# Last group of a four-layer graph network: values computed between queries and keys, odd tiles normalised on VectorE, a new order for the last passes

## The edit

All of it acts where a group is the last one (the places that the ORDER table gains belong to passes that issue nothing for other groups).

- The value products of layer 3 are issued between those of queries and keys, into psA; ScalarE copies them out between queries and keys.
- Tiles 1 and 3 of the four layer norms' scaling go to VectorE, tiles 0 and 2 stay on ScalarE.
- The bn_stats of the inner layer norm follow each half of the projection's sum.
- The TAIL table has new places, and the counts of spins are others.

The diff (the table's lines after; those before are cut to the ones that moved most):

```diff
 ORDER: ("A", "normalise_x", 0, (0, 1456, 0, 0)) -> (0, 1456, 1390, 0)
        ("B", "normalise_y", 0, (0, 782, 0, 0)) -> (0, 782, 790, 0)
        ("C", "normalise", 1, (0, 913, 0, 0)) -> (0, 913, 890, 0)
        ("C", "normalise", 2, (0, 1521, 0, 0)) -> (0, 1521, 1500, 0)
 TAIL = [
...
-    ("stats_x", 0, 0, (0, 0, 9, 5)), ("normalise_x", 0, 0, (0, 16, 0, 0)), ("stats_y", 0, 1, (0, 0, 0, 1)),
-    ("softmax", 0, 1, (0, 7, 1, 0)), ("softmax", 1, 1, (0, 10, 5, 0)), ("turn_probs", 0, 1, (8, 13, 0, 0)),
-    ("attend", 0, 1, (12, 0, 0, 0)), ("divide", 0, 1, (0, 0, 11, 0)), ("turn_y", 0, 0, (14, 18, 14, 0)),
-    ("mix1", 0, 0, (19, 0, 20, 11)), ("residual1", 0, 0, (0, 0, 21, 0)), ("turn_y", 1, 0, (21, 26, 25, 0)),
-    ("softmax", 0, 0, (0, 35, 28, 0)), ("softmax", 1, 0, (0, 36, 29, 0)), ("turn_probs", 0, 0, (34, 37, 0, 0)),
-    ("attend", 0, 0, (35, 0, 0, 0)), ("divide", 0, 0, (0, 0, 32, 0)), ("stats", 1, 2, (0, 0, 0, 3)),
-    ("mix3", 0, 2, (11, 0, 0, 0)), ("elu", 0, 2, (0, 15, 10, 6)), ("stats", 2, 2, (0, 0, 12, 7)),
-    ("normalise", 2, 2, (0, 19, 0, 0)), ("turn_c", 0, 1, (13, 17, 13, 0)), ("project", 0, 1, (15, 0, 15, 9)),
-    ("stats", 0, 1, (0, 0, 16, 10)), ("residual2", 0, 1, (0, 0, 17, 0)), ("stats", 1, 1, (0, 0, 19, 12)),
-    ("turn_c", 1, 1, (20, 24, 24, 0)), ("products_s", 0, 1, (0, 0, 23, 0)), ("normalise", 1, 1, (0, 23, 0, 0)),
-    ("products_s2", 0, 1, (22, 0, 0, 0)), ("logits3", 0, 1, (0, 0, 26, 0)), ("products_h", 0, 1, (27, 31, 0, 0)),
-    ("softmax3", 0, 1, (0, 32, 27, 0)), ("turn_att", 0, 1, (32, 33, 0, 0)), ("mix3", 0, 1, (33, 0, 0, 0)),
-    ("elu", 0, 1, (0, 34, 30, 15)), ("stats", 2, 1, (0, 0, 31, 16)), ("normalise", 2, 1, (0, 39, 0, 0)),
...
+    ("gate_r", 2, 0, (2, 6, 2, 5)), ("gate_z", 2, 0, (3, 7, 3, 0)), ("gate_w", 2, 0, (4, 0, 0, 0)),
+    ("gate_v", 2, 0, (6, 10, 0, 0)), ("update", 2, 0, (0, 0, 6, 0)), ("turn_h", 2, 0, (9, 0, 9, 0)),
+    ("stats_x", 0, 0, (0, 0, 10, 6)), ("normalise_x", 0, 0, (0, 17, 12, 0)), ("stats_y", 0, 1, (0, 0, 0, 1)),
+    ("product_q", 0, 1, (0, 0, 0, 4)), ("product_k", 0, 1, (0, 1, 0, 0)), ("product_v", 0, 1, (0, 2, 0, 0)),
+    ("softmax", 0, 1, (0, 8, 1, 0)), ("softmax", 1, 1, (0, 9, 4, 0)), ("turn_probs", 0, 1, (8, 14, 0, 0)),
+    ("attend", 0, 1, (12, 0, 0, 0)), ("divide", 0, 1, (0, 0, 11, 0)), ("turn_y", 0, 0, (14, 18, 15, 0)),
+    ("products_t", 0, 0, (16, 20, 0, 0)), ("products_v", 0, 0, (18, 22, 0, 0)), ("relate", 0, 0, (19, 23, 20, 0)),
+    ("mix1", 0, 0, (20, 0, 22, 11)), ("residual1", 0, 0, (0, 0, 25, 0)), ("turn_y", 1, 0, (22, 26, 28, 0)),
+    ("stats_y", 0, 0, (0, 0, 26, 13)), ("product_q", 0, 0, (23, 28, 0, 14)), ("product_k", 0, 0, (24, 29, 0, 0)),
+    ("normalise_y", 0, 0, (0, 25, 27, 0)), ("product_v", 0, 0, (11, 13, 0, 0)), ("scores", 0, 0, (27, 0, 0, 0)),
+    ("scores", 1, 0, (28, 0, 0, 0)), ("scores", 2, 0, (29, 0, 0, 0)), ("scores", 3, 0, (30, 0, 0, 0)),
+    ("softmax", 0, 0, (0, 31, 32, 0)), ("softmax", 1, 0, (0, 34, 33, 0)), ("turn_probs", 0, 0, (32, 35, 0, 0)),
+    ("attend", 0, 0, (34, 0, 0, 0)), ("divide", 0, 0, (0, 0, 35, 0)), ("stats", 1, 2, (0, 0, 0, 3)),
+    ("turn_c", 1, 2, (0, 4, 0, 0)), ("products_s2", 0, 2, (5, 0, 0, 0)), ("logits3", 0, 2, (0, 0, 5, 0)),
+    ("products_h", 0, 2, (7, 11, 0, 0)), ("softmax3", 0, 2, (0, 12, 7, 0)), ("turn_att", 0, 2, (10, 15, 0, 0)),
+    ("mix3", 0, 2, (13, 0, 0, 0)), ("elu", 0, 2, (0, 16, 14, 7)), ("stats", 2, 2, (0, 0, 16, 8)),
+    ("normalise", 2, 2, (0, 21, 8, 0)), ("turn_c", 0, 1, (15, 19, 17, 0)), ("project", 0, 1, (17, 0, 18, 9)),
+    ("stats", 0, 1, (0, 0, 19, 10)), ("residual2", 0, 1, (0, 0, 21, 0)), ("stats", 1, 1, (0, 0, 23, 12)),
+    ("turn_c", 1, 1, (21, 27, 30, 0)), ("normalise", 1, 1, (0, 24, 13, 0)), ("products_s", 0, 1, (0, 0, 29, 0)),
+    ("products_s2", 0, 1, (25, 0, 0, 0)), ("logits3", 0, 1, (0, 0, 31, 0)), ("products_h", 0, 1, (31, 32, 0, 0)),
+    ("softmax3", 0, 1, (0, 33, 34, 0)), ("turn_att", 0, 1, (33, 36, 0, 0)), ("mix3", 0, 1, (35, 0, 0, 0)),
+    ("elu", 0, 1, (0, 37, 36, 15)), ("stats", 2, 1, (0, 0, 38, 16)), ("normalise", 2, 1, (0, 39, 24, 0)),
+    ("turn_c", 0, 0, (36, 38, 37, 0)), ("project", 0, 0, (37, 0, 39, 17)), ("stats", 0, 0, (0, 0, 40, 18)),
...
 # wait for tile t: an odd tile of the last group is signalled by VectorE
+        def wait_tile(eng, s, g, n, t):
+            if not last_group(g):
+                eng.wait_ge(ln_out[s].s, ln_out[s].at(g, n * T + t + 1))
+            elif t % 2 == 0:
+                eng.wait_ge(ln_out[s].s, ln_out[s].at(g, (n * T + t) // 2 + 1))
+            else:
+                eng.wait_ge(ln_odd[s].s, (n * T + t) // 2 + 1)
...
 # TensorE
             def turn_y(g, n):
...
-                    spin_last(g, 0, 5)
+                    spin_last(g, 0, 4)
             def turn_c(g, n):
-                if n == 0:
-                    spin_last(g, 0, 3)
-                else:
-                    spin_last(g, 12, 0)
-                    spin_end(g, 40)
+                if n == 1:
+                    spin_last(g, 18, 0)
+                    spin_end(g, 42)
             def product_q(g, n):
...
+                if last_group(g):
+                    values(g, psA)
-            def product_v(g, n):
-                pe.wait_ge(qk_copied.s, qk_copied.at(g, 2))
+            def values(g, pair):
                 for t in range(T):
-                    last = token3(tok(pair0)[:, t, :], t, yTh, yTl, qkvh, qkvl, slice(2 * D, 3 * D))
+                    last = token3(tok(pair)[:, t, :], t, yTh, yTl, qkvh, qkvl, slice(2 * D, 3 * D))
                     if t % 2 == 1:
                         last.then_inc(v2_ready.s, 1)
+            def product_v(g, n):
+                if not last_group(g):
+                    pe.wait_ge(qk_copied.s, qk_copied.at(g, 2))
+                    values(g, pair0)
             def turn_probs(g, n):
-                    spin_last(g, 0, (3, 0, 5, 0)[r])
+                    spin_last(g, 0, (3, 0, 8, 0)[r])
             def attend(g, n):
-                spin_last(g, 0, 4)
             def project(g, n):
-                spin_end(g, 3)
+                spin_end(g, 7)
             def products_h(g, n):
-                    if t == 1 and last_group(g):
+                    if t == 0 and last_group(g):
                         spread_s(g)
             def turn_att(g, n):
-                spin_last(g, 3, 0)
-                spin_end(g, 13)
+                spin_end(g, 10)
 # ScalarE
             def norm(g, n, s, src, dst):
-                for t in range(T):
+                for t in range(0, T, 2 if last_group(g) else 1):
             def product_q(g, n):
+                copy_qk(g, 0, pair0)
+                if last_group(g):
+                    copy_v(g, psA)
             def product_v(g, n):
+                if not last_group(g):
+                    copy_v(g, pair0)
 # VectorE
             def norm(g, n, s, src, ready, per):
-                for t in range(T):
+                for t in range(0 if (s, n) == (2, 0) and last_group(g) else T):
+            def norm_odd(g, n, s, src, dst):
+                dve.wait_ge(ln_shift[s].s, ln_shift[s].at(g, max(n, 1)))
+                for t in range(1, T, 2):
+                    nc.vector.tensor_scalar(dst[:, t, :], src[:, t, :], ln_rs[s][:, t:t + 1], ln_nb[s][:, t:t + 1],
+                                            ALU.mult, ALU.add).then_inc(ln_odd[s].s, 1)
+            def normalise_y(g, n):
+                if last_group(g):
+                    dve.wait_ge(pre3_ready.s, pre3_ready.at(g - 1, T))
+                    norm_odd(g, 0, 1, pre2, y2)
             def project(g, n):
...
+                    if last_group(g):
+                        dve.wait_ge(o2_ready.s, o2_ready.at(g, k + 1))
+                        for t in (2 * k, 2 * k + 1):
+                            nc.vector.bn_stats(ln_st[2][:, t, :], c.y3[:, t, :]).then_inc(ln_stats[2].s, 1)
```

More of the change, by code:

```diff
@@ L80 @@
     ("gate_r", 1, 0, (0, 0, 0, 2)), ("neighbours", 2, 0, (0, 3, 0, 0)), ("gate_u", 2, 0, (1, 5, 0, 0)),
-    ("gate_r", 2, 0, (3, 6, 3, 4)), ("gate_z", 2, 0, (4, 8, 4, 0)), ("gate_w", 2, 0, (5, 0, 0, 0)),
-    ("gate_v", 2, 0, (6, 9, 0, 0)), ("update", 2, 0, (0, 0, 6, 0)), ("turn_h", 2, 0, (9, 0, 8, 0)),
-    ("stats_x", 0, 0, (0, 0, 9, 5)), ("normalise_x", 0, 0, (0, 16, 0, 0)), ("stats_y", 0, 1, (0, 0, 0, 1)),
-    ("product_q", 0, 1, (0, 0, 0, 8)), ("product_k", 0, 1, (0, 1, 0, 0)), ("product_v", 0, 1, (0, 2, 0, 0)),
@@ L85 @@
-    ("softmax", 0, 1, (0, 7, 1, 0)), ("softmax", 1, 1, (0, 10, 5, 0)), ("turn_probs", 0, 1, (8, 13, 0, 0)),
-    ("attend", 0, 1, (12, 0, 0, 0)), ("divide", 0, 1, (0, 0, 11, 0)), ("turn_y", 0, 0, (14, 18, 14, 0)),
-    ("products_t", 0, 0, (16, 20, 0, 0)), ("products_v", 0, 0, (17, 21, 0, 0)), ("relate", 0, 0, (18, 22, 18, 0)),
-    ("mix1", 0, 0, (19, 0, 20, 11)), ("residual1", 0, 0, (0, 0, 21, 0)), ("turn_y", 1, 0, (21, 26, 25, 0)),
-    ("stats_y", 0, 0, (0, 0, 22, 13)), ("product_q", 0, 0, (23, 27, 0, 14)), ("product_k", 0, 0, (24, 28, 0, 0)),
@@ L90 @@
```

(91 more changed lines are left out.)

## The computation

```python
def _layernorm(x, axis=-1, eps=1e-05):
    m = jnp.mean(x, axis=axis, keepdims=True)
    v = jnp.var(x, axis=axis, keepdims=True)
    return (x - m) / jnp.sqrt(v + eps)
...
    # layer 3: attention over 8 heads, projection, inner layer norm
    qkv = (x @ w_qkv).reshape(b, n, 3, H, hd).transpose(2, 0, 3, 1, 4)
    q, k, v = (qkv[0], qkv[1], qkv[2])
    attn = jnp.einsum('bhnd,bhmd->bhnm', q, k) * scale
    attn = jnp.where(attn_mask[None, None] == 0, -jnp.inf, attn)
    attn = jax.nn.softmax(attn, axis=-1)
    o = jnp.einsum('bhnm,bhmd->bhnd', attn, v).transpose(0, 2, 1, 3).reshape(b, n, d)
    o = o @ w_proj + b_proj
...
    return o + ln
...
x = _layernorm(x + gated_3_steps(x, adj, ...))   # layer 1
x = _layernorm(x + relate(x, adj, Wq, Wk, Wv))   # layer 2
x = _layernorm(x + attention(x, w_qkv, ..., adj))# layer 3
x = _layernorm(x + graph_attention(x, W, a, beta, adj))  # layer 4
```

## Where the time went without the edit

| | |
|---|---|
| time, median of 3 | 1474.85 us (1474.69 to 1476.9) |
| profiled execution, its own time | 1473.68 us |
| its span | 1471.7 us |
| busy PE / DVE / ACT / POOL over the span | 97% / 75% / 62% / 26% |
| TensorE busy, 0 to 1300 us | 1275.23 us, granted clock 1.00 |
| TensorE busy, 1440 to 1455 us | 13.41 us, granted clock 0.89 |
| TensorE busy, 1455 to 1472 us | 3.60 us, granted clock 0.76 |

### One profiled run, no edit

The page is one execution under the profiler, slowest core; times in us unless marked ns, Lnnn a source line. Parts: engine busy times, 40 slices in busy tenths (PEclk is TensorE's granted clock), DMA queues, the critical chain, the costliest instruction groups (busy, mean ns, idle before and its releaser), DMA issues.

```text
span 1471.7 us, 30602 instructions
## 1 busy us (share of the span) xinstructions
PE 1422.6 (97%) x11757; PEld 1221.7 (83%) x11757; DVE 1110.9 (75%) x2694; ACT 905.8 (62%) x1648; POOL 383.3 (26%) x367
## 2 busy tenths in 40 slices
PE   7999999999999999999999999999999999999886
PEld 6778788888888888888888888888888888888774
DVE  4555678778787877878787787878878787787865
ACT  4555566666666666666666666666666666656542
POOL 4111311403232140313214131321413123132412
PEclk9999999999999999999999999999999999999998
DMA  5000100001010000100000010000001000000000
GB/s 170 1 29 1 30 2 16 30 1 44 1 29 14 14 29 0 43 0 15 28 14 29 0 43 0 14 29 14 29 0 43 0 14 29 14 14 0 15 11 20
DMA packets 29340, 30.43 MB, mean 21 GB/s; under 512 B 1809, under 2 KB 28177, under 8 KB 29297
## 3 DMA queue, kind: packets, MB, share of 16 engines
q1 hardware_dynamic: 28672, 29.43, 6.2%
q0 software_dynamic: 624, 0.40, 0.1%
HBM read 21.44 MB, written 8.39 MB: 20 GB/s over the span
## 4 chain that ended last, share of the span: by engine, by line
PE 86%; DVE 8%; ACT 3%; issue 2%; POOL 1%; DMA 0%; DVEq 0%; SPq 0%; ACTq 0%; POOLq 0%
PE psA L555 45%; PE psB L555 9%; PE psB L570 6%; PE psC L570 6%; PE psA L617 4%; PE psA L669 3%; PE psB L743 2%; PE psB L679 2%; PE psB L798 2%; PE psC L870 2%; ACT vbd L1047 1%; DVE h_tok L1199 1%; DVE al L1164 1%; PE psB L728 1%; PE psC L679 1%
## 5 line engine op out<-in xcount | busy, mean ns | idle before, releaser
L426 POOL TENSOR_TENSOR hl<-tr,hh 128x512 fp32r<-128x512 f32 x96 | 122.5, 1296 | 425.9 <-ACT hh L955 425.9
L943 ACT COPY tz<-psA 128x512 f32<-128x512 f32 x96 | 56.3, 587 | 123.1 <-PE psA L555 123.1
L1169 DVE SCALAR_TENSOR_TENSOR tr<-tr,h 128x512 f32<-128x512 f32 x96 | 76.2, 805 | 55.5 <-ACT tr L951 55.2
L951 ACT ACTIVATE tr<-psA,bias_r 128x512 f32<-128x512 f32 x96 | 66.0, 688 | 71.7 <-PE psA L555 71.7
L1164 DVE TENSOR_TENSOR al<-psA,ah 128x512 fp32r<-128x512 f32 x96 | 62.1, 684 | 57.2 <-ACT ah L938 57.1
L966 ACT ACTIVATE th<-psA,bias_h 128x512 f32<-128x512 f32 x96 | 66.0, 688 | 59.9 <-PE psA L555 59.5
L1156 DVE TENSOR_TENSOR hl<-h,hh 128x512 fp32r<-128x512 f32 x96 | 63.3, 687 | 43.5 <-ACT hh L933 41.9
L1175 DVE TENSOR_TENSOR tz<-psA,tz 128x512 f32<-128x512 f32 x96 | 66.2, 690 | 32.1 <-PE psA L555 32.1
L555 PE MATMUL psA<-hh,u3h 128*128 128x512 f32 x192 | 80.0, 417 | 5.5 <-DVE al L1164 5.5
L433 POOL TENSOR_TENSOR ln_rsA<-ln_veA,minus_half 128x4 f32<-128x4 f32 x16 | 20.3, 1269 | 249.3 <-DVE ln_nmA L1217 249.3
L1181 DVE TENSOR_TENSOR th<-th,h 128x512 f32<-128x512 f32 x96 | 65.9, 686 | 20.9 <-ACT th L966 20.9
(11 more groups left out here) (275 smaller groups left out, 4552.9 us busy)
## 6 DMA issues: line engine op xcount, KB each, us to landing
x_in<-in_x_dram SPq DMA_DIRECT2D x16, 512.0 KB, 4.2
x_res<-in_x_dram SPq DMA_DIRECT2D x16, 512.0 KB, 3.6
out_dram<-y SPq DMA_DIRECT2D x15, 512.0 KB, 3.0
probs<-in_L_gnn_w_w_dram SPq DMA_DIRECT2D x2, 512.0 KB, 6.0
y<-in_L_gnn_w_qkv_dram SPq DMA_DIRECT2D x2, 384.0 KB, 10.7
probsT<-in_L_gnn_u_w_dram SPq DMA_DIRECT2D x2, 256.0 KB, 7.0
probsT<-in_L_gnn_w_w_dram SPq DMA_DIRECT2D x1, 512.0 KB, 8.5
out_dram<-tr SPq DMA_DIRECT2D x1, 512.0 KB, 2.9
```

What stands on the lines that cost most here:

```text
L426: nc.gpsimd.tensor_tensor(rhl[:, f, :], rh[:, f, :], rhh[:, f, :].bitcast(F32), ALU.subtract).then_inc(rhl_ready.s, 1)
L943: nc.scalar.copy(tz[:, f, :], psA[:, f, :]).then_inc(u_copied.s, 1)
L951: nc.scalar.activation(tr[:, f, :], psA[:, f, :], ACT.Tanh, bias=bias_r[:, f:f + 1], scale=0.5).then_inc(tr_ready.s, 1)
L1169: nc.vector.scalar_tensor_tensor(out=rh[:, f, :], in0=tr[:, f, :], scalar=1.0, in1=h[:, f, :], op0=ALU.add, op1=ALU.mult).then_inc(rh_read ...
```

## Expected

The loop was taken as TensorE-bound and unchanged, the gain lying in the last group's engine-to-engine chain, last 110 us or so: 3.0 + 3.0 + 0.6 - 1.0 + 0.7 + 0.7 - 0.5 = 6.5 us saved, 1468.4 us (1464.0 to 1472.2).

## On the chip

| | before | after |
|---|---|---|
| time, median of 10 | 1474.88 us (1472.2 to 1477.62) | 1471.14 us (1468.81 to 1472.72) |
| span of the profiled execution | 1471.7 us | 1469.3 us |

The account below looks back on a forecast made before the run.

Parts of the forecast that it names:

- Three scalings: Last group's layer norm scaling, two passes each on ScalarE and VectorE: about 1.0 us saved three times, 3.0 us; first norm's hidden.
- Values ahead of keys, attention softmax ahead of the other group's: Last group's attention: value copies under key products (2.4 us), softmax first (3.5 us), less spread 0.6 and logits 2.2; net 3.0 saved.
- Division no longer behind the other group's elu: Before the last group's division, the elu of the group before no longer holds VectorE: 0.6 us saved.
- split for the projection now behind it: The other group's elu, two pairs, now stands on VectorE between division and the split for the projection: 1.0 us lost.
- Statistics behind each half of the sum of the projection: Inner layer norm behind the projection: statistics following each half of the sum take half of 1.32 us, 0.7 us saved.
- New order ahead of the first residual: Ahead of 1391.91 us, residual and statistics of the group before come nearer the last group's chain: 0.5 us lost.
- Earlier spread and better covered waits: In the last group's tail, the earlier spread and better covered waits together: 0.7 us saved.
- The strongest other way: VectorE's fuller order delays residual and projection's split several us, TensorE idles, its clock falls: 1478 us; only slower overall given, 0.04.

## Afterwards

### Why the prediction was right in direction and too high in size

The main cause of the gain: the last group's chain got shorter, by two steps of about the same size, the scaling of its layer norms on two engines at once (2.8 us) and the earlier attention softmax (2.8 us, half by its place ahead of the other group's softmax and half by the values); waits that the new order put on the chain took part of it back. The prediction said 6.5 us saved, 1468.4 us; measured were 3.7 us, 1471.14 us. The tail, from the last step that the change doesn't touch to the end, was 141.97 us before and 137.89 us after, 4.08 us less. The other group is the group before the last, whose passes share the engines with the chain. The shares below come from one trace of each kernel. With the scaling put back on ScalarE alone the kernel took 1475.46 us, level with before (ratio 1.0005, 0.9995 to 1.0015), and the tail grew to 142.82 us; part of this went with a lower clock of TensorE.

- **Three scalings, about 1.0 us each (3.0 us).** Right in size: on ScalarE alone they cost 0.87, 0.87 and 1.03 us, 2.77 us together. The prediction held the first layer norm's scaling for hidden. In the new order this is open: the same run started the first residual 0.97 us later, but with a granted clock of 0.53 to 0.61 ahead of it. That run also lost 1.35 us in a stretch where TensorE's granted clock was 0.78 to 0.88; the prediction had no term for that, and what made the clock fall is not shown.
- **Values ahead of keys, attention softmax ahead of the other group's (3.0 us net).** The net is right, in part by luck: the stage from the second scaling to the softmax, which holds one scaling of 1.0 us too, was forecast 4.0 us shorter and was 3.93 us shorter, but the parts differ. The softmax order was put at 3.5 us, counted from the last copy of the values. The scores, which no order removes, took 1.59 us of that, and the order was worth 1.38 us. The values were put at 2.4 us less 2.8 us for the other group's spread (the turn of layer 4's logit terms) and logits. With them behind the keys again the tail was 1.70 us longer, 0.25 us of it at a lower clock: 1.45 us. The copies of the keys, behind those of the values on ScalarE, now lead to the scores, and VectorE's logits passes hold the softmax for only 0.37 us.
- **Division no longer behind the other group's elu (layer 4's activation), split for the projection now behind it (0.6 us saved, 1.0 us lost).** Right: 0.51 us saved and 1.01 us lost.
- **Statistics behind each half of the sum of the projection (0.7 us saved).** This is the step that failed most: the stage from the split to the passes with gamma got 0.47 us longer. The other group's last statistics now stand between split and sum on VectorE, and its power ahead of the adds on GpSimd; the prediction put no price on them. With the elu and the last bn_stats of that group left out on VectorE this stage took 6.33 us, 0.96 us less than after the change and 0.49 us less than before it, so the saving is there; the stage between division and split took 0.83 us less, and the whole tail 2.04 us.
- **New order ahead of the first residual (0.5 us lost).** Right in kind, too small: the residual came 1.24 us later. With the old order there and the first layer norm on ScalarE it came at the old place, and the tail was 1.39 us shorter than after the change (1470.19 us, ratio 0.9966, 0.9954 to 0.9977; the time alone does not tell it from the kernel after). The cause is VectorE finishing the other group's residual and statistics while GpSimd's power lay ready: it was done at 1393.64 us and used at 1394.83 us.
- **Earlier spread and better covered waits (0.7 us).** Together with the third scaling 1.7 us were forecast and 1.48 us came, of which the scaling is 0.87 us. The granted clock in 1445 to 1450 us was 0.69 before and 1.00 after, so the remaining 0.61 us are not divided between the spread and the clock.
- **The strongest other way** (VectorE holds up residual and split by several us and TensorE's clock falls) came true by 1.2 and 1.0 us, without the fall of the clock. In another run, where VectorE scaled its two tiles of the first layer norm beside GpSimd's adds, TensorE paused for 3.19 us and the granted clock was 0.57 in 1376 to 1380 us, behind that pause.

What stays open: how the first residual's 0.97 us divide between its scaling and the clock, why the clock fell where it did, and the 0.28 us that the stage to the third scaling got longer, of which up to 0.2 us is the scatter of that stage.

### To carry to other kernels

In a tail where one chain passes from engine to engine, half of a scaling moved to an idle engine is worth about the time of the passes moved (0.87 to 1.03 us for two passes of 0.5 us here), but each pass of another group that is put on the chain's engine has to be priced as a wait, with the engine's whole queue between two steps of the chain, and GpSimd's too. A transfer or copy moved off the chain brings only the distance to whatever ends next: four copies of 0.6 us brought 1.45 us, since two other copies took their place. A wait that is to be saved has to be counted from the end of all that must come before it: of 3.5 us, 1.59 us were the scores. Where the scatter of the time is as large as the effect, count from a step that both kernels share, and compare the granted clock of both in each stage.

### What the runs showed of the hardware

- VectorE's tensor_scalar on two 128x256 tiles in SBUF took 0.73 us alone and 2.31 us while GpSimd ran two adds of 128x512; GpSimd had started first (1371.87 against 1372.25 us), and VectorE ended 0.15 us behind it. A pass over 128x4 took 0.57 us instead of 0.17 us in the same way (1436.69 to 1437.26 us, GpSimd's adds to 1437.24 us). The Trainium skill, "SBUF — State Buffer", section "Who interferes with whom", says that a VectorE tensor_scalar in a two-port mode and a GpSimd instruction lock each other out for whole instructions, the first one winning; the trace agrees with it in the order and the waiting, and does not show the mode.
- TensorE's granted clock can differ between two executions of the same order: 0.61 in 1397 to 1400 us in the run with the values last, 1.00 in 1395 to 1405 us in the kernel after, at steps that are the same in both.
- Times of one kernel go with the mean granted clock of the execution: with the old order ahead of the first residual and VectorE still scaling there, three executions at 0.997 took 1468.52 to 1470.3 us, four at 0.992 took 1474.11 to 1475.26 us.
- Much of the scatter lies in front of the tail: the step that all share started between 1328.51 and 1331.41 us in the seven traces. The three with no fall of the clock in the 50 us stretches ahead of it (1.00 in each) reached it at 1328.51 to 1329.73 us, the four with one stretch at 0.97 at 1330.15 to 1331.41 us.
